# Sliding attention: probabilities turned by a product with a scaled identity, and the output projected inside the stage

### What does this kernel compute?

```python
q = _rmsnorm(_rope(q), q_norm_w)
k = _rmsnorm(_rope(k), k_norm_w)
mask = (cols <= rows) & (rows - cols <= WINDOW)
scores = jnp.einsum('bqgtd,bqgsd->bqgts', q, k) / math.sqrt(D_HEAD)
scores = jnp.where(mask[None, None, None], scores, NEG)
attn = jax.nn.softmax(scores, axis=-1)
out = jnp.einsum('bqgts,bqgsd->bqgtd', attn, v)
out = out.transpose(0, 3, 1, 2, 4).reshape(Bx, Tx, QPG * N_KV * D_HEAD)
return out @ wo.T
```

### What was edited?

The turn of the probabilities is a matrix product with an identity whose rows are multiplied by one over the row sum, which VectorE makes for each unit (a reciprocal of two columns, and a product of 256 columns). The sums of the values then come out divided, with the heads' channels on the partitions. ScalarE copies them to SBUF for each half tile (four units), and TensorE multiplies them by the output weight in the same stage. The copy of a whole tile, its transposes back and its multiplication are gone, and so is the following stage `project` (it stays in use elsewhere). The scores run two units ahead, over three banks of PSUM in place of two, and VectorE takes the maxima of the next unit before the reciprocal of this one. The planned length of the stage is 132 in place of 128 for it and 21 for the projection.

```diff
--- before.py
+++ after.py
@@ -1195,22 +1195,23 @@
     c.free(at)
 
 
-def window(c, q, kk, v, rs, out, length=0.0):
+def window(c, q, kk, v, rs, weight, length=0.0):
 
     nc = c.nc
     at = c.at
     HP = QH // 2
     units = [(j, hp) for j in range(NT) for hp in range(HP)]
     n_u = len(units)
+    LEAD, HALF = 2, HP // 2
     probs = [c.take(4 * P).rearrange("p (g n) -> p g n", g=2) for _ in range(2)]
+    scale = [c.take(2 * P).rearrange("p (g n) -> p g n", g=2) for _ in range(2)]
     turned = [c.take(4 * P) for _ in range(2)]
     nmax, nb, zs = (c.take(NT * QH) for _ in range(3))
-    rz = c.take(QH)
-    sumw = HP * P
-    lifted = c.take(sumw)
-    scored, biased, expd, tready, copy_a, copy_v, summed, normed, lift, back = c.sems(
-        "window", scored=n_u, biased=n_u, exp=2 * n_u, turned=n_u, copied_act=n_u // 2, copied_dve=n_u // 2, summed=n_u, normed=NT, lifted=NT,
-        turned_back=NT)
+    summedT = [c.pv[:, n, :] for n in range(2)]
+    n_h = 2 * NT
+    scored, biased, expd, scaled, tready, copy_a, copy_v, summed, kept, projected = c.sems(
+        "window", scored=n_u, biased=n_u, exp=2 * n_u, scaled=n_u, turned=n_u, copied_act=n_u // 2, copied_dve=n_u // 2,
+        summed=n_u, kept=n_h, projected=n_h)
 
     def first(j):
         return max(j - 1, 0)
@@ -1224,11 +1225,7 @@
         return [(t - t0, t, min(P, T - t * P)) for t in range(t0, j + 1)]
 
     def S(u):
-        return c.ps[:, u % 2, 0:2 * cols(units[u][0])].rearrange("p (g n) -> p g n", g=2)
-
-    def O(j):
-        b = 2 if j % 2 == 0 else 6
-        return c.ps[:, b:b + 2, :].rearrange("p b n -> p (b n)")[:, 0:sumw]
+        return c.ps[:, (0, 1, 6)[u % 3], 0:2 * cols(units[u][0])].rearrange("p (g n) -> p g n", g=2)
 
     def pair(u):
         j, hp = units[u]
@@ -1239,8 +1236,8 @@
         def _(pe):
             def scores(u):
                 j, hp = units[u]
-                if u >= 2:
-                    pe.wait_ge(*expd(2 * (u - 1)))
+                if u >= 3:
+                    pe.wait_ge(*expd(2 * (u - 2)))
                 t0, w = first(j) * P, cols(j)
                 pe.matmul(S(u), q[:, j, hp, :], kk[:, :, t0:t0 + w], start=True, stop=True)
                 m = c.masksb[:, 0:w] if j else c.masksb[:, P:P + w]
@@ -1249,45 +1246,49 @@
 
             def turn(u):
                 j, _ = units[u]
-                pe.wait_ge(*expd(2 * (u + 1)))
+                pe.wait_ge(*scaled(u + 1))
                 if u >= 2:
                     pe.wait_ge(*(copy_a, copy_v)[u % 2](u // 2))
                 for g in range(2):
                     for n, _, r in tiles(j):
-                        last = pe.transpose(c.ps[0:r, 4 + u % 2, (2 * n + g) * P:(2 * n + g + 1) * P],
-                                            probs[u % 2][:, g, n * P:n * P + r], c.W("ident"))
+                        last = pe.matmul(c.ps[0:r, 4 + u % 2, (2 * n + g) * P:(2 * n + g + 1) * P],
+                                         probs[u % 2][:, g, n * P:n * P + r], scale[u % 2][:, g, :], start=True, stop=True)
                 last.then_inc(tready.sem, 1)
 
             def times_v(u):
                 j, hp = units[u]
                 pe.wait_ge(*(copy_a, copy_v)[u % 2](u // 2 + 1))
-                if hp == 0 and j >= 2:
-                    pe.wait_ge(*normed(j - 1))
+                if hp % HALF == 0 and u >= HP:
+                    pe.wait_ge(*kept(u // HALF - 1))
                 here = tiles(j)
                 for g in range(2):
-                    o = O(j)[g * D:(g + 1) * D, hp * P:(hp + 1) * P]
+                    o = c.ps[g * D:(g + 1) * D, 2 + hp // HALF, hp % HALF * P:(hp % HALF + 1) * P]
                     for n, t, r in here:
                         last = pe.matmul(o, v[0:r, t, :], turned[u % 2][0:r, (2 * n + g) * P:(2 * n + g + 1) * P],
                                          start=(n == 0), stop=(n == len(here) - 1))
                 last.then_inc(summed.sem, 1)
 
-            def turn_back(j):
-                pe.wait_ge(*lift(j + 1))
-                for hp in range(HP):
-                    last = pe.transpose(O(j)[:, hp * P:(hp + 1) * P], lifted[:, hp * P:(hp + 1) * P], c.W("ident"))
-                last.then_inc(back.sem, 1)
-
-            scores(0)
+            def project(n):
+                j, half = n // 2, n % 2
+                pe.wait_ge(*kept(n + 1))
+                for m in range(HALF):
+                    hp = half * HALF + m
+                    last = pe.matmul(c.ps[:, 7, j * D:(j + 1) * D], summedT[n % 2][:, m * P:(m + 1) * P], weight(hp),
+                                     start=(hp == 0), stop=(hp == HP - 1))
+                last.then_inc(projected.sem, 1)
+
+            for u in range(LEAD):
+                scores(u)
             for u in range(n_u):
-                if u + 1 < n_u:
-                    scores(u + 1)
+                if u + LEAD < n_u:
+                    scores(u + LEAD)
                 turn(u)
                 if u:
                     times_v(u - 1)
-                if units[u][1] == 2 and units[u][0]:
-                    turn_back(units[u][0] - 1)
+                if u >= HALF + 2 and (u - 2) % HALF == 0:
+                    project((u - 2) // HALF - 1)
             times_v(n_u - 1)
-            turn_back(NT - 1)
+            project(n_h - 1)
 
         def copy(eng, u):
 
@@ -1305,11 +1306,11 @@
 
         @block.scalar
         def _(act):
-            def lift_sums(j):
-                act.wait_ge(*summed((j + 1) * HP))
-                if j:
-                    act.wait_ge(*back(j))
-                nc.scalar.activation(lifted, O(j), ACT.Copy).then_inc(lift.sem, 1)
+            def keep_sums(n):
+                act.wait_ge(*summed((n + 1) * HALF))
+                if n >= 2:
+                    act.wait_ge(*projected(n - 1))
+                nc.scalar.activation(summedT[n % 2], c.ps[:, 2 + n % 2, 0:HALF * P], ACT.Copy).then_inc(kept.sem, 1)
 
             for u, (j, hp) in enumerate(units):
                 act.wait_ge(*biased(u + 1))
@@ -1321,33 +1322,37 @@
                                          scale=rs[:, n:n + 1], accum_out=zs[:, n:n + 1]).then_inc(expd.sem, 1)
                 if u and (u - 1) % 2 == 0:
                     copy(act, u - 1)
-                if hp == 1 and j:
-                    lift_sums(j - 1)
+                if u >= HALF + 1 and (u - 1) % HALF == 0:
+                    keep_sums((u - 1) // HALF - 1)
                 c.fetch.scales(act, (u + 1) / n_u)
-            lift_sums(NT - 1)
+            keep_sums(n_h - 1)
 
         @block.vector
         def _(dve):
             link = linker(c, dve)
 
-            def end_tile(j):
-                dve.wait_ge(*back(j + 1))
-                link(nc.vector.reciprocal(rz, zs[:, j * QH:(j + 1) * QH]))
-                nc.vector.tensor_tensor(out[:, j, :].rearrange("p (h d) -> p h d", h=QH),
-                                        O(j).rearrange("p (h d) -> p h d", h=QH), bc(rz, [P, QH, D], 2),
-                                        ALU.mult).then_inc(normed.sem, 1)
-
-            for u, (j, hp) in enumerate(units):
+            def bias(u):
                 dve.wait_ge(*scored(u + 1))
                 link(nc.vector.tensor_reduce(nmax[:, pair(u)], S(u), AX.X, ALU.max, negate=True))
                 nc.vector.tensor_tensor(nb[:, pair(u)], nmax[:, pair(u)], rs[:, pair(u)], ALU.mult).then_inc(biased.sem, 1)
+
+            bias(0)
+            for u in range(n_u):
+                if u + 1 < n_u:
+                    bias(u + 1)
+                dve.wait_ge(*expd(2 * (u + 1)))
+                if u >= 2:
+                    dve.wait_ge(*tready(u - 1))
+                link(nc.vector.reciprocal(zs[:, pair(u)], zs[:, pair(u)]))
+                nc.vector.tensor_tensor(scale[u % 2], bc(c.W("ident"), [P, 2, P], 1), bc(zs[:, pair(u)], [P, 2, P], 2),
+                                        ALU.mult).then_inc(scaled.sem, 1)
                 if u and (u - 1) % 2:
                     copy(dve, u - 1)
-                if hp == 3 and j:
-                    end_tile(j - 1)
                 c.fetch.adds(dve, (u + 1) / n_u)
             copy(dve, n_u - 1)
-            end_tile(NT - 1)
+            dve.wait_ge(*projected(n_h))
+            hf = c.h[:, :, :].rearrange("p t d -> p (t d)")
+            nc.vector.tensor_tensor(hf, hf, c.ps[:, 7, 0:NT * D], ALU.add)
 
     c.free(at)
 
@@ -2018,13 +2023,12 @@
 
     norm(c, c.h[:, :, :])
     c.free()
-    wq, wo = shared(QH)
+    wq, _ = shared(QH)
     wk = c.take(2 * TP).rearrange("p (g n) -> p g n", g=2)
     wv = c.take(NT * D).rearrange("p (t d) -> p t d", d=D)
     rs = c.take(NT * QH)
     rotary(c, wq, wk, wv, rs)
-    window(c, wq, wk, wv, rs, wo, length=128.0)
-    project(c, wo, lambda m: c.W("wa_o")[:, m * D:(m + 1) * D], QH * D // P, length=21.0)
+    window(c, wq, wk, wv, rs, lambda m: c.W("wa_o")[:, m * D:(m + 1) * D], length=132.0)
     norm(c, c.h[:, :, :])
     experts(c, "m2", "capacity", ACT.Relu, 2, length=57.0)
     norm(c, c.h[:, :, :])
```

### What does the profiler show before the change?

The page is one execution under the profiler, slowest core; times in us unless marked ns, Lnnn a source line. Parts: engine busy times, 40 slices in busy tenths (PEclk is TensorE's granted clock), DMA queues, the critical chain, the costliest instruction groups (busy, mean ns, idle before and its releaser), DMA issues.

```text
span 6105.5 us, 57942 instructions
## 1 busy us (share of the span) xinstructions
PE 3322.6 (54%) x17016; PEld 2187.9 (36%) x17016; DVE 3427.5 (56%) x10316; ACT 2579.8 (42%) x6394; POOL 3127.3 (51%) x3076
## 2 busy tenths in 40 slices
PE   5405503509685003878650652581096977877868
PEld 3103202205544002545420332351055564645646
DVE  5896697714555942464565257742125467565565
ACT  2223423425464223556442443463232556454544
POOL 0177777777777777777777777767600000000000
PEclk9756655757797555878765675785577988988989
DMA  1011111112121112222111121111100000000000
GB/s 66 9 50 47 46 50 50 44 51 52 51 52 51 49 48 51 51 51 52 47 47 50 51 51 51 49 47 50 45 1 1 1 6 1 1 2 2 1 2 2
DMA packets 102650, 217.84 MB, mean 36 GB/s; under 512 B 52288, under 2 KB 52288, under 8 KB 102080
## 3 DMA queue, kind: packets, MB, share of 16 engines
q0 software_dynamic: 98304, 201.52, 13.0%
q1 hardware_dynamic: 4032, 12.62, 0.5%
HBM read 213.19 MB, written 0.75 MB: 35 GB/s over the span
## 4 chain that ended last, share of the span: by engine, by line
POOL 28%; PE 28%; DVE 24%; issue 11%; ACT 7%; ACTq 1%; DMA 1%; DVEq 0%; POOLq 0%; SPq 0%
POOL fetched L295 28%; PE psum L1069 6%; PE psum L1056 3%; PE psum L1040 3%; PE psum L1489 2%; PE psum L1498 2%; DVE fetched L348 2%; DVE arena L788 2%; DVE arena L797 2%; DVE arena L796 2%; PE psum L483 1%; PE psum L1373 1%; PE psum L1245 1%; DVE arena L792 1%; DVE arena L784 1%
## 5 line engine op out<-in xcount | busy, mean ns | idle before, releaser
L295 POOL DMA_INDIRECT fetched<-in_table_dram,rows x3072 | 3127.0, 1018 | 1280.6 <-issue 930.1
L322 ACT ACTIVATE fetched<-fetched,row_weights 128x128 f32<-128x128 f32 x3072 | 935.3, 390 | 975.6 <-DMA fetched<-in_table_dram,rows 945.4
L532 PE MATMUL psum<-weights,normed 128*64 128x128 f32 x276 | 67.1, 416 | 1425.4 <-DVEq L222 1082.4
L348 DVE TENSOR_TENSOR fetched<-fetched 128x1024 f32<-128x1024 f32 (+2 forms) x576 | 447.9, 778 | 623.0 <-ACT fetched L322 612.7
L1182 DVE TENSOR_REDUCE arena<-psum 128x1 f32<-128x735 f32 (+5 forms) x384 | 295.1, 769 | 538.8 <-PE psum L1044 352.8
L532 PEld LDWEIGHTS psum<-weights,normed 128*64 128x64 f32 x276 | 40.9, 164 | 1442.9 <-DVEq L222 1087.6
L1138 ACT ACTIVATE arena<-psum,arena 128x735 f32<-128x735 f32 (+5 forms) x384 | 287.7, 750 | 523.8 <-DVE arena L1182 523.7
L1056 PE MATMUL psum<-weights,arena 128*128 128x128 f32 x2112 | 345.5, 298 | 112.4 <-ACT arena L1109 76.9
L1056 PEld LDWEIGHTS psum<-weights,arena 128*128 128x128 f32 x2112 | 255.7, 155 | 174.0 <-ACT arena L1138 108.0
L1069 PE MATMUL psum<-arena 128*32 128x128 f32 (+1 forms) x2304 | 287.7, 276 | 0.0
L483 PE MATMUL psum<-conv_weight,arena 128*128 128x64 f32 x384 | 82.9, 421 | 332.6 <-DMA arena<-in_x_dram 332.6
(11 more groups left out here) (315 smaller groups left out, 7010.0 us busy)
## 6 DMA issues: line engine op xcount, KB each, us to landing
fetched<-in_table_dram,rows POOLq DMA_INDIRECT x3072
weights<-in_weights_dram SPq DMA_DIRECT2D x1, 7793.5 KB, 24.7
arena<-in_x_dram SPq DMA_DIRECT2D x4, 392.0 KB, 3.1
arena<-in_raw_dram SPq DMA_DIRECT2D x1, 1540.0 KB, 6.7
arena<-in_dist_dram SPq DMA_DIRECT2D x1, 687.5 KB, 4.1
out_dram<-hidden SPq DMA_DIRECT2D x4, 160.0 KB
out_dram<-hidden SPq DMA_DIRECT2D x4, 23.8 KB
```

Source lines behind the costliest of these rows:

```text
L295: pool.indirect_dma_start(self.rows[s][:, k, :], None, table, bass.IndirectOffsetOnAxis(ap=c.idx[:, b % RING, n:n + 1], axis=0)).then_inc( ...
L322: last = nc.scalar.activation(r[:, k, :], r[:, k, :], ACT.Copy, scale=c.wgt[:, b % RING, n:n + 1])
L348: self.link(nc.vector.tensor_tensor(r[:, 0:n, :], r[:, 0:n, :], r[:, n:2 * n, :], ALU.add))
```

### How long did it take before?

| what | value |
|---|---|
| time before, median of 3 | 6097.59 us (6069.2 to 6100.03) |
| the profiled execution | 6107.33 us, span 6105.5 us |
| TensorE busy | 3322.6 us, 54% of the span |
| VectorE busy | 3427.5 us, 56% |
| ScalarE busy | 2579.8 us, 42% |
| GpSimd busy | 3127.3 us, 51%; in slices 2 to 29 of 40, idle in the last 11 |
| chain that ended last | GpSimd 28%, TensorE 28%, VectorE 24% |

### What was expected?

GpSimd's gathers were taken to pace three batches, with only the last batch's stages paid in full. There -25 + 5 + 18 - 12 gave about 14 us less: 6083 us, 8 times in 10 between 6052 and 6106.

### Did it help?

New time over old: 1.0041, so close to no change.

The changed kernel took 6121.36 us (median of 11 runs, 6109.57 to 6129.54) against 6096.37 for the kernel before (11 runs, 6069.2 to 6110.97): a ratio of 1.0041, 95% interval 1.0028 to 1.0055. It is about 25 us slower; 14 us less were forecast. The profiled execution of the changed kernel took 6109.57 us, the fastest of its 11, and the profiled one of before, 6107.33 us, was slower than the median; so the two traces lie closer together than the medians, and a trace is read here for where the time goes, not for the sum.

A forecast was written before the change was run, and what follows sets the result against it.

The forecast's parts named there:

- 14 us less: Whole kernel, gained in the last batch's window and projection: the sum -25 + 5 + 18 - 12, about 14 us less.
- the 25 us of the sum: Last batch: removing the projection stage saves its 25.65 us less the closing add of 0.55, so 25 us.
- the price of the turn: Each unit's turn of the probabilities: if columns set the time, 0.40 us more per unit, some 18 us in all.
- The projection put back: Inside the changed stage: four products per half tile, about 5 us over 48 units, from eight in 0.84 us.
- the work gone from the tiles' ends: Each tile's end: turning back and scaling gone, estimated to save 1.5 to 2.5 us a tile, 12 us in all.
- Its sum per unit: VectorE in each unit: two more operations, its sum staying near 2.1 us, below TensorE's new 2.9.
- The slower case that was named: Look-ahead misses reciprocal and scaling: units 3.3 us, late adds stall GpSimd, about 6130 us; slower by over 0.5%: 0.09.

### Why was the prediction wrong?

**The main cause.** The change is slower because it plans the stage too short. GpSimd gathers table rows into three slots beside the stages, and VectorE's adds set a slot free; an add stands in the program where the summed planned lengths reach the time at which its rows are due. The diff sets the planned length of window and projection from 149 to 132 us, while beside the gathers the pair went from about 158 to 146 us. Every stage behind it is then reckoned to begin 17 us earlier, though it really comes only some 10 to 13 us earlier; so the adds fall into later places of the program, some of them behind waits of VectorE, the slots come free late, and GpSimd, whose gathers set when each batch can begin, stands. With the planned length alone put back to 149 the changed kernel took 6074.98 us, 0.49% less than the kernel before; with the planned length alone cut by 17 us the old kernel took 6153.59 us, 0.75% more. So the plan costs 0.75% on the old stage and 1.0041 / 0.9951 = 1.0090, 0.9%, on the new one (0.7% by the changed kernel's single later run of 6115.11 us), and the new stage itself is worth 0.49% where the plan stays as it was.

**The step that failed.** The prediction said that GpSimd waited for a free slot for only 70.7 us in all, so that the change could win or lose little there. These 70.7 us say how well the plan of before fitted; they are no bound on what another plan loses. The waits were 35.1 us with the new stage and the old plan, 85.0 and 88.8 with the new plan, 124.2 with the old stage and the short plan, and the last gather started at 4381.9, 4428.9 and 4433.4, and 4467.6 us against 4407.2. GpSimd's own busy time does not order these: it was 3135.0 us with the old plan kept, 3136.5 and 3135.4 with the new one. The planned length in the diff, which changes no instruction of the attention but only where the adds stand, was described ahead of the prediction and given no term in its sum.

**The other batches.** It was said that in the other three batches a faster stage only waits longer for the gathers. With the old plan kept, the last gather came 25 us earlier than before. The adds stand at the same places in the program, the program gets there 6 to 13 us sooner by the stage's own time, and a wait for a slot shrinks or goes: after the third batch's window a wait of 15.58 us in the kernel before has no row in that run. Where the gathers wait for adds, a shorter stage beside them pays.

**The last batch.** Window and projection fell from 148.6 to 139.3 us in the two profiles, 9.4 us for a forecast of 14. The removed stage did take the 25 us of the sum, and the price of the turn was right: a unit (two heads of one tile of queries) went from 2.37 to 2.76 us, 0.39 for a forecast of 0.40. The projection put back is the term that was mis-sized; it costs more than the 5 us forecast: four units with it take 4783.60 - 4771.68 = 11.92 us, four without would take 11.04, so 0.88 us twelve times, 10.6 us. The row read for the 5 us, eight records in 0.84 us, was taken for eight products. An f32 product leaves two records here, as the counts show (96 records for the 48 products of the projection in one stage), so it was four. What is left of the 9.4 us puts the work gone from the tiles' ends near 12 us, as it was estimated. The 0.40 of the turn was then right for a wrong reason: a product of 64 columns takes 0.21 us (0.84 / 4), one of 128 columns 0.22 (0.89 / 4), so the columns did not set it. Each record with 128 columns of weights comes out at 0.11 us, the transpose's single one too (0.44 / 4), and the products with the values, with 64 columns of weights and the same 128 moving ones, at 0.59 / 8 = 0.07.

The Trainium skill, "TensorE: Matmul & The Clock Gate", section "LDWEIGHTS (loading the stationary operand)", says that a load's time goes with the columns of the weights. The trace agrees in kind, 0.11 us against 0.07; no run here changed the weights alone, and the values' products of two heads also write to separate halves of the partitions.

The removed 25 us were for the most part taken at a lowered clock, at which the prediction did not look. The projection of the last batch in the kernel before, a row of its chain (start us, us, what):

```profile
4849.81 1.60 PE psum L1373 x8
```

Eight records took 1.60 us here and 0.84 near the projection's end, at 4867.04. The pair before, the part of its projection at the low clock, and the changed stage (stretch, its length, busy us and records of TensorE, its weight loads, VectorE, ScalarE and GpSimd, granted clock, DMA share, GB/s):

```profile
4722.15:4870.78 148.63, 139.67 (x864) 88.33 (x864) 61.17 (x137) 80.01 (x239) 0.00 (x0) 0.90 0.00 1
4845.12:4864.30 19.18, 19.18 (x92) 18.89 (x93) 0.00 (x0) 4.78 (x8) 0.00 (x0) 0.50 0.00 1
```

```profile
4731.49:4870.75 139.26, 136.04 (x944) 96.20 (x944) 77.11 (x221) 74.86 (x233) 0.00 (x0) 0.97 0.00 1
```

For 19.18 us of the projection the granted clock was 0.50 (1.2 of 2.4 GHz). In the 7 us ahead of it TensorE had stood four times, for 0.25 to 1.65 us; in the changed kernel it worked without a break up to 4864.6 us, and the clock stayed at 1.00 to the end of the stage. At full clock those 19.18 us would be 9.6 us shorter, an estimate by which the clock makes up the whole 9.4 us, and the new stage has about as much work in it as the pair that it replaces. The kernel with the old stage and the short plan agrees: there the clock was low for some 10 us of the projection, and the pair took 144.7 us. No run held the clock fixed, so this stays an estimate, and what made the clock fall is not shown.

**VectorE.** Its sum per unit was put near 2.1 us, below TensorE's 2.9. It is 0.69 for the maxima, 0.16 for their product with the rows' scale, 0.17 for the reciprocal, 0.43 for the scaling and 0.34 for half a copy, 1.8 us. The look-ahead covers it: TensorE has no wait in the last batch's tiles between 4752 and 4840 us. The slower case that was named, a unit of 3.3 us with late adds behind it, did not occur; adds came late, but by the plan, with the unit at 2.76. That its 6130 us lie near the measured 6121 is chance.

**The rest of the tail.** From the last gather to the end the three profiles with the new stage need 1678.9, 1679.9 and 1680.0 us, the two with the old one 1698.3 and 1697.8. Of these 18 to 19 us the stage explains 5 to 11; most of the rest lies in the last batch's attention, which the change does not touch. The medians do not bear these 18 to 19 us out: with a last gather 21.7 us later they would leave the change 2 us slower, and 25 were measured; with the old plan kept and a last gather 25.3 us earlier they would make 44 us, and 29 were measured. So the saving in the tail is shown for single executions only; what varies in it from one execution to the next no run isolates.

### What carries over to other kernels?

Where work is placed in the program by a table of stage lengths, a change of a stage is two changes, and the new length belongs to the forecast with a term of its own: here 17 us in one number cost 0.7 to 0.9%, more than the rewriting of the stage brought. Put in the length that the stage measures beside the load (of the four pairs of stage and plan here, the one that fitted to 3 us waited least; a still longer plan was not tried), and look first at the waits of the engine that the plan is to feed; a small wait there shows a good fit, not a small stake. And before a row's time is divided by its count, ask how many records one operation leaves, and before a stage's time is booked as a gain, look at the clock that it ran at.

### What did the runs show of the hardware?

The last batch's attention, 822 TensorE records in every kernel, took 183.5 and 187.7 us in the two profiles with the old window and 172.8, 176.8 and 176.8 in the three with the new one, though it runs ahead of that window. The granted clock differs. The stretches of the attention, before and then after (stretch, its length, busy us and records of TensorE, its weight loads, VectorE, ScalarE and GpSimd, granted clock, DMA share, GB/s):

```profile
4417.20:4600.70 183.50, 173.10 (x822) 109.40 (x822) 52.43 (x111) 63.74 (x160) 0.00 (x0) 0.76 0.00 1
```

```profile
4438.90:4611.70 172.80, 162.70 (x822) 105.37 (x822) 52.09 (x111) 63.75 (x160) 0.00 (x0) 0.81 0.00 1
```

In both, TensorE stands at 0.50 (1.2 of 2.4 GHz) from 23 to 63 us after the batch begins, busy all the while; over the next 40 us the mean grant is 0.55 before and 0.92 after, so the clock rose sooner. No run isolates why. It is worth 7 to 15 us between a profile with the old window and one with the new, as much as the whole gain measured for the stage in that batch.

The clock also differs in the window stage of the other three batches: the mean grant over window and projection was 0.91, 0.91 and 0.90 in the kernel before and 0.96, 0.96 and 0.95 over the changed stage, so part of the 10 to 13 us that the stage gained there goes with the clock too; no run separates the two.
